# Output projection over four row groups, x transposed one round earlier, and separate banks for the last sums, in an attention and experts kernel

**Trace summary.** How to read it: one execution, slowest core, us unless ns; L and a number is a source line. 1 busy time by engine, 2 the same in 40 slices (tenths; PEclk the granted TensorE clock), 3 DMA queues, 4 the chain that set the end, 5 groups by cost and what they waited for, 6 DMA issues and landing times.

```text
span 659.6 us, 17885 instructions
## 1 busy us (share of the span) xinstructions
PE 515.5 (78%) x7131; PEld 407.9 (62%) x7132; DVE 571.0 (87%) x712; ACT 362.2 (55%) x866; POOL 308.1 (47%) x215
## 2 busy tenths in 40 slices
PE   2998868363665789897989899896989898998544
PEld 2998765141443467676767677775867677775224
DVE  6977999999879999989599989696499999499763
ACT  3875655333333467676656575756556665555360
POOL 3210785888880054444154454344145554446080
PEclk9998958777686799999999898988889998999877
DMA  9998627233449466766487766566277865765898
GB/s 248 342 396 271 230 75 211 70 86 85 97 105 208 103 137 138 141 134 138 104 200 144 151 125 129 123 135 137 65 151 149 171 133 116 141 136 99 253 189 136
DMA packets 89729, 102.24 MB, mean 155 GB/s; under 512 B 6513, under 2 KB 72625, under 8 KB 85809
## 3 DMA queue, kind: packets, MB, share of 16 engines
q0 software_dynamic: 23888, 47.34, 39.3%
q1 hardware_dynamic: 65664, 53.73, 27.9%
q10 hardware_dynamic: 96, 0.03, 0.0%
HBM read 46.39 MB, written 28.47 MB: 113 GB/s over the span
## 4 chain that ended last, share of the span: by engine, by line
PE 40%; DVE 36%; issue 10%; ACT 9%; DMA 4%; ACTq 0%; DVEq 0%
PE part_ps L784 12%; DVE EXY L1056 9%; PE bank L805 7%; PE bank L753 6%; PE bank L815 5%; DVE WW L1042 5%; DVE Bb L1023 5%; DVE EXY L1019 5%; PE bank L764 4%; DVE WW L1066 2%; DMA EXY<-in_L_attn_x 2%; DMA z_dram<-EXY 2%; ACT WW L612 2%; ACT x_bg L563 2%; PE bank L744 2%
## 5 line engine op out<-in xcount | busy, mean ns | idle before, releaser
L454 POOL DMA_INDIRECT z_dram<-XH x72 | 153.8, 2136 | 106.5 <-ACT XH L619 90.3
L784 PE MATMUL part_ps<-EXY,ident 32*32 32x384 f32 x4096 | 134.7, 570 | 58.6 <-DVE OO L1072 58.6
L1056 DVE TENSOR_TENSOR EXY<-EXY,VW 128x2048 f32<-128x2048 f32 x64 | 143.6, 2284 | 0.0
L784 PEld LDWEIGHTS part_ps<-EXY,ident 32*32 32x32 f32 x4096 | 75.7, 111 | 103.4 <-issue 82.4
L655 ACT ACTIVATE parts<-part_ps 128x1536 f32<-128x1536 f32 x32 | 46.4, 1451 | 141.2 <-PE part_ps L784 141.2
L448 POOL DMA_INDIRECT xs_dram<-XH,slot x64 | 99.3, 1552 | 50.5 <-DVE slot L996 31.3
L612 ACT ACTIVATE WW<-bank,WW 128x128 f32<-128x128 f32 x288 | 82.5, 379 | 27.0 <-PE bank L805 27.0
L469 POOL DMA_DIRECT2D EXY<-Bb x29 | 27.7, 955 | 136.1 <-DVE Bb L1023 136.1
L805 PE MATMUL bank<-WW 128*128 128x128 f32 x576 | 81.2, 285 | 11.4 <-ACT WW L612 9.7
L805 PEld LDWEIGHTS bank<-WW 128*128 128x128 f32 x576 | 73.4, 199 | 16.6 <-issue 14.2
L815 PE MATMUL bank<-WW 128*128 x576 | 83.2, 289 | 0.0
(11 more groups left out here) (131 smaller groups left out, 667.2 us busy)
## 6 DMA issues: line engine op xcount, KB each, us to landing
EXY<-Bb POOLq DMA_DIRECT2D x29, 1024.0 KB
WW<-w_dram SPq DMA_DIRECT2D x72, 258.0 KB, 2.8
xs_dram<-Bb POOLq DMA_DIRECT2D x6, 780.0 KB, 10.7
XH<-xs_dram SPq DMA_DIRECT2D x72, 65.0 KB, 2.5
EXY<-in_L_attn_x SPq DMA_DIRECT2D x8, 512.0 KB, 5.6
x_bg<-in_L_attn_x SPq DMA_DIRECT2D x8, 512.0 KB, 6.3
z_dram<-EXY SPq DMA_DIRECT2D x8, 512.0 KB, 7.7
out<-in_L_attn_x SPq DMA_DIRECT2D x8, 512.0 KB, 8.2
```

Source lines behind the costliest of these rows:

```text
L454: pool.indirect_dma_start(out=z_dram, in_=ysb[:, k % NYS, :], in_offset=None, out_offset=bass.IndirectOffsetOnAxis(ap=xs[:, k % NXS, D + 1 ...
L784: ins = pe.matmul(part_ps[cols, i, 0:3 * N], ident[rows, rows], triple(n)[rows, :, key * N:(key + 1) * N], start=(g == 0), stop=(g == H // ...
L1056: ins = dve.tensor_tensor(view(triple(n)[:, ev_at(n) + d, :]), view(triple(n)[:, e_at(n), :]), keys(VW[:, m, d, 0, p0:p0 + HP, :]), ALU.mult)
```

**Timings so far.**

| | before |
|---|---|
| median (lowest, highest) | 659.68 us (659.15, 663.13) |
| profiled execution: time, span | 661.36 us, 659.6 us |
| mean granted TensorE clock | 0.897 |
| busy: VectorE, TensorE, ScalarE, GpSimd | 571.0, 515.5, 362.2, 308.1 us |
| `finish` of one round: L1066, L1067, L1072 | 0.95, 0.42, 0.61 us |
| VectorE busy in 118 to 243, 243 to 360, 360 to 477, 477 to 585, 585 to 660 us | 117.0, 106.1, 93.7, 96.6, 54.2 us |

**Computes.**

```
xn = layernorm(x)
qkvw = xn @ w_qkvw                    # 4 groups of q, k, v, w; head size 2
attn = softmax(q @ k.T * 2**-0.5)     # 16 x 16 heads, per token and group position
s = (attn @ v) * w @ w_out
y = expert(xn);  out_ffn = alpha * y + (1 - alpha) * xn
x = x + s * silu(out_ffn)
```

**Change tried.**

- `project` puts all four row groups of the output projection into one call in q = 1: one in a `work` bank, three in banks 1 to 3 of `part_ps`, which are free between ScalarE's copy and the next additions. The additions of q = 2 wait for the copies of the projection.
- The transposes of the next group's x go from the start of q = 4 to q = 3, behind `sum_quads`; its four normalising parts on ScalarE go from q = 0, 1, 2, 3 to q = 0, 1 and twice in q = 2.
- O is laid out as (q, d, r, head), so that `finish` writes 256 adjacent elements and the transpose of O reads every 16th; w_out's rows are loaded in the matching order, in 16 transfers of which there were 4.
- The 72 expert tiles are spread anew over the rounds 7 to 28.
- The sums of the last three rounds go to the banks of the experts' hidden layer and output; the additions of rounds 30 and 31 no longer wait for `finish(29)` and `finish(30)`. Products with the gate ahead of the last two finishes: 0 and 7, which were 3 and 9.
- In the start phase normalised x has five staging buffers, which were three, and the scale and offset are written to their final place, without two copies per group.

```diff
-FFN = [0] * FFN_AT + [3] * 6 + [4, 3, 3] * 3 + [3, 4, 4, 4, 3, 3, 3]
+FFN = [0] * FFN_AT + [3] + [3, 3, 3, 3, 3, 4, 3, 3] * 2 + [4, 4, 3, 4, 4]
-PROJECT = {1: (0, 1), 3: (2, 3)}
+PROJECT_AT, XT_AT = 1, 3
+NORMALISE = {0: (0,), 1: (1,), 2: (2, 3)}
-PRODUCTS = (3, 9)
+PRODUCTS = (0, 7)
...
-    if q == 4 and not last:
-        uses += [("xT", bg + 1, j) for j in range(4)]
...
+def late_uses(n):
+    if q == XT_AT and bg < NBG - 1:
+        return [("xT", bg + 1, j) for j in range(4)]
+    return [("proj", bg - 1, 0)] if q == PROJECT_AT and bg else []
...
-        O = OO[:, 0:H * D].rearrange("p (h c) -> p h c", h=H)
+        O = OO[:, 0:H * D].rearrange("p (q d r h) -> p q d r h", q=NQ, d=2, h=H)
...
-        sum_ps = part_ps[:, 0, :]
+        sum_bank = [part_ps[:, 0, :]] * (NS - 3) + [hT_ps[:, :], y_ps[:, :], hT_ps[:, :]]
+        proj_bank = [part_ps[:, n, :] for n in range(1, NI)]
...
-                    if q < 4 and not last:
-                        normalise(bg + 1, q)
+                    for part in NORMALISE.get(q, ()) if not last else ():
+                        normalise(bg + 1, part)
...
-                        ins = pe.transpose(dst[:, k * P:(k + 1) * P], O[:, 4 * j + k, :], perm[:, :])
+                        ins = pe.transpose(dst[:, k * P:(k + 1) * P], O[:, :, :, :, 4 * j + k].rearrange("p q d r -> p (q d r)"), perm[:, :])
...
                     pe.wait_ge(part_ready, n)
-                    pe.wait_ge(f_ready, n)
+                    pe.wait_ge(f_ready, min(n, NS - 3))
+                bg, q = divmod(n, NQ)
+                if q == PROJECT_AT + 1 and bg:
+                    pe.wait_ge(proj_ready, bg * NI)
...
-                                if j % 2 == 0:
-                                    even = dst
-                                    continue
-                                pe.wait_ge(wo_in, 16 * NI)
-                                copied("oT", n, 3)
-                                project((even, dst), (j - 1, j))
+                                if kind == "xT":
+                                    fill(kind, n, j, dst)
+                                else:
+                                    pe.wait_ge(wo_in, 16 * 4 * NI)
+                                    copied("oT", n, 3)
+                                    project([dst] + proj_bank, range(NI))
...
-                dve.tensor_copy(RS[:, g * GT:(g + 1) * GT], rs[:, s, :])
-                dve.tensor_copy(NM[:, g * GT:(g + 1) * GT], nm[:, s, :])
-                if g >= 3:
-                    dve.wait_ge(xnT_ps, g * 2 - 4)
-                    dve.wait_ge(xhat_ready, g - 2)
-                    dve.wait_ge(xn_out[s], 16 * (g // 3))
+                if g >= NXN:
+                    dve.wait_ge(xnT_ps, 2 * (g - NXN + 1))
+                    dve.wait_ge(xhat_ready, g - NXN + 1)
+                    dve.wait_ge(xn_out[g % NXN], 16 * (g // NXN))
...
-                dst = O[:, :, i * C + 2 * p0:i * C + 2 * p0 + 2 * HP].rearrange("p h (r d) -> p d r h", d=2)
-                dve.tensor_tensor(dst, osb[:, :, :].rearrange("p d (r h) -> p d r h", h=H),
+                dve.tensor_tensor(O[:, q, :, :, :], osb[:, :, :].rearrange("p d (r h) -> p d r h", h=H),
                                   VW[:, i, :, 1, p0:p0 + HP, :], ALU.mult).then_inc(f_ready, 1)
```

More of the change, by code:

```diff
@@ L37 @@
 FILL = 12
-GT = 8
+GT, NXN = 8, 5
 NG = NT // GT
@@ L93, in step_uses @@
     return uses
-def proj_uses(n):
+def late_uses(n):
     bg, q = divmod(n, NQ)
-    return [("proj", bg - 1, j) for j in PROJECT.get(q, ()) if bg]
+    if q == XT_AT and bg < NBG - 1:
+        return [("xT", bg + 1, j) for j in range(4)]
+    return [("proj", bg - 1, 0)] if q == PROJECT_AT and bg else []
 def tile_uses(n):
@@ L115, in ring_uses @@
         tiles = tile_uses(n)
-        uses += step_uses(n) + tiles[:1] + proj_uses(n) + tiles[1:]
+        uses += step_uses(n) + tiles[:1] + late_uses(n) + tiles[1:]
         if n == START_EXPERTS[0]:
@@ L192, in program @@
         x_st = flat[:, 0:NT * D]
-        xn_st = [v.rearrange("p (k d) -> p k d", k=GT) for v in (flat[:, (NG + n) * G:(NG + n + 1) * G] for n in range(3))]
+        xn_st = [v.rearrange("p (k d) -> p k d", k=GT) for v in (flat[:, (NG + n) * G:(NG + n + 1) * G] for n in range(NXN))]
         xnT_g = QK[:, :, :, :, :, :].rearrange("p a b c r h -> p (a b c r h)")[:, 0:GT * P]
         fill_rows = Bb[:, 0:FILL * RW]
-        b2f, b2r = (flat[0:E, 11 * G + n * D:11 * G + (n + 1) * D] for n in range(2))
-        b2t = [flat[0:E, 12 * G + n * D:12 * G + n * D + D // 2].bitcast(BF16) for n in range(3)]
+        b2f, b2r = (flat[0:E, 13 * G + n * D:13 * G + (n + 1) * D] for n in range(2))
+        b2t = [flat[0:E, 14 * G + n * D:14 * G + n * D + D // 2].bitcast(BF16) for n in range(3)]
         taken = 0
@@ L224, in program @@
         mv = early(6 * GT).rearrange("p (s k n) -> p s k n", s=3, n=2)
-        dev, rs, nm, sq, dev2, rs2 = (early(3 * GT).rearrange("p (s k) -> p s k", s=3) for _ in range(6))
+        dev, sq, dev2, rs2 = (early(3 * GT).rearrange("p (s k) -> p s k", s=3) for _ in range(4))
         bank = [ctx.enter_context(nc.psum_tensor(f"bank{n}", [P, 512], F32)) for n in range(4)]
@@ L243, in program @@
         zeroed, scattered = sems("zeroed", "scattered")
-        xn_out = sems("xn_out0", "xn_out1", "xn_out2")
+        xn_out = [sem(f"xn_out{n}") for n in range(NXN)]
         b2_in, b2_ready, w1_out, x_out, wo_in = sems("b2_in", "b2_ready", "w1_out", "x_out", "wo_in")
@@ L329, in store_xn @@
                 sp.wait_ge(xn_ready, g + 1)
-                sp.dma_start(z_dram[g * GT * P:(g + 1) * GT * P, :].rearrange("(k p) d -> p k d", p=P), xn_st[g % 3])\
-                    .then_inc(xn_out[g % 3], 16)
+                sp.dma_start(z_dram[g * GT * P:(g + 1) * GT * P, :].rearrange("(k p) d -> p k d", p=P), xn_st[g % NXN])\
+                    .then_inc(xn_out[g % NXN], 16)
             for e in range(E):
@@ L368, in _ @@
             for i in range(NI):
-                sp.dma_start(wo[i * Q4:(i + 1) * Q4, :, :], w_out.rearrange("(j c) d -> c j d", c=Q4)).then_inc(wo_in, 16)
+                for half in range(2):
+                    for d in range(2):
+                        at = i * Q4 + half * 2 * HP + d * HP
+                        sp.dma_start(wo[at:at + HP, :, :], w_out.rearrange("(j s r d) n -> s d r j n", s=2, r=HP, d=2)[half, d])\
+                            .then_inc(wo_in, 16)
             for bg in range(NBG):
@@ L477, in _ @@
                     add_score(step + DVE_ADDS)
-            for n in range(3):
-                pool.wait_ge(xn_out[n], 16 * ((NG + 2 - n) // 3))
+            for n in range(NXN):
+                pool.wait_ge(xn_out[n], 16 * ((NG + NXN - 1 - n) // NXN))
             done = 0
@@ L514, in second_norm @@
                 for k in range(GT):
-                    ins = act.activation(xhat[:, g * GT + k, 0:D], xn_st[s][:, k, :], ACT.Copy,
+                    ins = act.activation(xhat[:, g * GT + k, 0:D], xn_st[g % NXN][:, k, :], ACT.Copy,
                                          scale=rs2[:, s, k:k + 1])
@@ L669, in _ @@
                         if m == 0:
-                            for use in proj_uses(bg * NQ + q):
+                            for use in late_uses(bg * NQ + q):
                                 evac(*use, next_bank(*use))
+                                if use[0] == "proj":
+                                    for j in range(1, NI):
+                                        evac("proj", bg - 1, j, proj_bank[j - 1])
                         if m == EXP_BEHIND and (not last or q < NQ - 2):
@@ L704, in group @@
                     for k in range(4):
-                        ins = pe.transpose(work[j][:, k * P:(k + 1) * P], xn_st[s][:, 4 * j + k, :], ident[:, :])
+                        ins = pe.transpose(work[j][:, k * P:(k + 1) * P], xn_st[g % NXN][:, 4 * j + k, :], ident[:, :])
                     ins.then_inc(xnT_ps, 1)
@@ L790, in sum_quads @@
                 pe.wait_ge(part_ready, n + 1)
+                if n == NS - 3:
+                    pe.wait_ge(h_ready, FT * FC)
+                    pe.wait_ge(y_ready, FT + 1)
+                if n == NS - 1:
+                    pe.wait_ge(f_ready, n - 1)
                 for i in range(4):
-                    ins = pe.matmul(sum_ps[i * Q4:(i + 1) * Q4, 0:3 * N], quad[:, :], parts[:, i, :], start=True, stop=True)
+                    ins = pe.matmul(sum_bank[n][i * Q4:(i + 1) * Q4, 0:3 * N], quad[:, :], parts[:, i, :], start=True, stop=True)
                 ins.then_inc(sum_ready, 1)
@@ L888, in _ @@
                             sum_quads(bg * NQ + q)
-                            for kind, n, j in proj_uses(bg * NQ + q):
+                            for kind, n, j in late_uses(bg * NQ + q):
                                 dst = next_bank(kind, n, j)
-                                if j % 2 == 0:
-                                    even = dst
-                                    continue
```

(31 more changed lines are left out.)

**Outcome.** Faster: a run takes 3.5% less time than it did.

The changed kernel takes 638.24 us (median of 4 runs, 636.63 to 639.06). The ratio to the kernel before is 0.9651 with a 95% interval of 0.9611 to 0.9691: 22.8 us or 3.5% faster than the kernel before, which took 661.04 us in the same comparison (median of 4 runs, 659.15 to 663.13; the 659.68 above is that of three of them). The forecast was 623 us, with a range of 611 to 637. The profiled execution took 639.06 us with a span of 637.3 us.

A forecast was written before the change was run, and what follows sets the result against it. VectorE was taken to bound the rounds, standing still only for late sums from TensorE. Waits -25, finish -5, start -4.5, end -4 and +2 for a wait already counted gave -36, to 623 us, range 611 to 637.

The forecast's parts named there:

- TensorE's lateness bounds the rounds, and about 25 us of waits go: Rounds: VectorE waits 49.1 us in 11 waits for late sums from TensorE; 24 are left, so -25 us.
- The move of the x transposes is the centre of it: Three q = 4 rounds: VectorE's wait of 6.96 us falls to about 1.8 with the transposes a round earlier.
- All four row groups take the time of two, so q = 1 stays as long: Output projection: four row groups use separate rows and take the time of two; q = 1 stays as long, q = 3 becomes lighter.
- VectorE stands still only where the sums come late, so nothing else comes on the path in group 0: Rounds between finishes: VectorE has about 15.65 us of own work and stands still only for late sums, 49.1 us.
- The start loses 3.9 us of staging wait and the small copies, -4.5: Start phase: the 3.9 us wait for a staging buffer and sixteen small copies go, -4.5 us.
- The finish is 0.2 us shorter, -5: Finish: adjacent writes take 0.61 us towards 0.42, about 0.2 times two dozen rounds that VectorE bounds, -5 us.
- The end gains 4 us less 2: End: additions no longer wait 5.08 us for a finish, -4 left behind silu; 2 taken off for a wait counted above.

**Why it became faster, and why by less than forecast.**

**The main cause** is the single call of the output projection. TensorE is nearly full in the rounds with experts (117.7 of 131.8 us busy in group 2), and VectorE, which bounds the kernel otherwise, stood still 49.1 us for its sums. With the projection alone put back into two calls through the ring of `work` banks, the kernel took 660.08 us (ratio 0.9981, 0.9958 to 1.0005) against 638.24: without the single call nothing of the gain is left. That includes the three extra banks, which were not tried apart from it. The call also needs its company: with the old spread of expert tiles alone put back the kernel took 646.47 us, with the transposes of x alone 644.51. The new tiles alone, put into the kernel before, gave nothing (659.37 us). A call over two row groups occupied TensorE for 4.93 us with the bank waits around it, two for 9.9; the single call takes 5.97, so 3.9 are saved in each of three groups, about 12 of the 22 us by this estimate. It also lets the experts end earlier, 4 us ahead of the third last finish instead of at it, so that the loads for silu no longer hold up the last sums (5.64 us of wait against 11.96); from finish 29 to the end that is 5.5 us. The remainder lies in group 2, which also had the lower granted clock with two calls, 0.93 against 0.99, and for the same 1827 matmuls 10.8 us more of busy time on TensorE, where group 1 had 2.8 more; its causes are not separated. The clock is not the whole: the fastest run with two calls took 656.25 us at a mean clock of 0.902, the fastest of the changed kernel 636.63 us at 0.901. Whether a single call alone, put into the kernel before, would give the whole was not tried.

Point by point:

- *TensorE's lateness bounds the rounds, and about 25 us of waits go.* Right, and in size too: up to finish 29 the waits for sums fell from 46.2 to 22.4 us, -23.8.
- *The move of the x transposes is the centre of it.* Its mechanism was right, with 6.96 us of wait in round 12 down to 1.62, but it was given too much weight. Put back alone it cost 6.3 us (ratio 0.9782); with two calls kept it is worth nothing (660.08 against 660.02 us). Beside a single call it takes 4.4 and 5.2 us from the waits of rounds 12 and 20, beside two calls only 1.2 and 2.4, and in group 0 it costs 4 to 6 us either way. So it pays where the single call has cleared the round that it moves into. The difference between 6.3 us and nothing is not much larger than the spread of the runs; the waits of single rounds in the traces support it.
- *All four row groups take the time of two, so q = 1 stays as long.* The matrix part does: in two variants of the changed kernel, with the transposes of x put back and with the scatters spread, one call of four groups ran through without a pause and took 3.85 us, as the 3.84 of two groups. But the call stopped for 1.77, 2.04 and 0.74 us, and the wait of round 10 rose from 1.77 to 3.61 us. The Trainium skill, "TensorEngine Tiling (Array Packing)", section Key Properties, says that different tiles can load weights and multiply in parallel; the trace agrees, with four row groups in steps of 0.11 us.
- *VectorE stands still only where the sums come late, so nothing else comes on the path in group 0.* This step failed, and it is the largest miss: the wait for adds was put at nothing and grew by 8.2 us, of the 14 us between the forecast sum and the measured one. Group 0 became 4.38 us longer. In the kernel before, TensorE's lateness in round 4 (4.69 us) hid that GpSimd needs about 17.9 us for nine scatters and an add, where VectorE's round takes 15.6; with that lateness gone, VectorE waits 9.9 us for adds queued behind scatters, before 1.73. With seven scatters between adds instead of nine that wait vanished and group 0 took 133.14 us for 136.97, yet the kernel took 636.12 us (ratio 0.9638, 0.9575 to 0.9702, against 0.9651), since the experts' first rows then came later and one round waited 8.34 us. So the wait was shown to be the queue's, and most of it was not to be had by this reordering.
- *The start loses 3.9 us of staging wait and the small copies, -4.5.* It lost 0.71. The staging wait is gone, and behind it VectorE waits 1.85 and 3.74 us for ScalarE, whose copies of the routing scores end only 0.7 us earlier (55.5 for 56.2 us): the start runs at ScalarE's and TensorE's pace.
- *The finish is 0.2 us shorter, -5.* The instruction is (0.61 to 0.42 us), but it overlaps its neighbours and a round went from 15.66 to 15.57 us: some 2.4 us in all, what is left of the stretch from finish 0 to 29 after the waits (-18.0 + 23.8 - 8.2).
- *The end gains 4 us less 2.* From finish 29 on it gained 3.57. The additions of rounds 30 and 31 do start earlier, and the copy of the last sums stands behind silu on ScalarE, as forecast.

The sum of the profile's stretches is -22.3 us: -0.7 start, -23.8 waits for sums, +8.2 waits for adds, -2.4 finishes, -3.6 end. The forecast was -36 us (its terms add up to -36.5). The step that failed is the sum for the early stretches: start and group 0 were taken at the full price of the wait removed, without looking at the engine that would be late next. In its place the runs showed 8.2 us of new waits behind GpSimd's queue in group 0 and a start that gained 0.7 us instead of 4.5; the finishes gave 2.4 instead of 5.

**What to carry to other kernels.**

When one engine waits for another, list who would be next: a removed wait is worth only the distance to the second latest producer, here GpSimd's queue in group 0 and ScalarE in the start. On a nearly full engine look for work that occupies it twice for what it can do once (two row groups out of four), and test parts in pairs, since a move that needs room gives little until something else makes the room. Work that ends ahead of the last rounds can count a second time, if loads at the end wait for it.

**What the runs showed of the hardware.**

**A dense call can outrun its instructions.** The changed kernel and the three variants that keep the single call (old transposes, old tiles, scatters spread) have twelve such calls between the rounds. Nine of them paused, for up to 2.1 us. Of 24 calls over two row groups, in the kernel before and in three variants, three paused, for 0.34, 0.47 and 0.81 us. All twelve pauses follow a transfer on the instruction queue: TensorE resumes 2.2 to 2.4 us after the transfer starts. The transfer of the pause above (268.87 to 270.64), in the DMA view of 268 to 269 us (packets, MB, share of 16 engines):

```profile
q8 instruction: 1, 0.02, 6.0%
```

A single call without a pause has 256 records, weight loads and matmuls together, in 3.85 us, a call of two groups 128 in 3.84. That TensorE ran out of instructions is inferred from this agreement in time. That a pause costs time on the path can be read from the call ahead of round 18: with a pause of 2.04 us in it the round waited 4.08 us in the changed kernel, and in two variants with the same tiles and no pause there it waited 1.40 and 1.71 us. The Trainium skill, "Runtime: NRT & Kernel Launch", section Instruction fetch mechanics, says that instructions arrive in blocks of 16 KiB, 256 instructions; the profile agrees, 59 packets and 0.97 MB on this queue. The section also says that fetching is hidden because dispatch is slower; by that rule the pauses would not be there, and here one held the call up for 2.04 us.

**A scatter of GpSimd can take twice as long beside a busy VectorE.** Timeline of the kernel before, where VectorE stands until 187.48, scatters and the operations of VectorE after it:

```profile
184.01 0.96 POOL L448 DMA_INDIRECT xs_dram<-XH,slot  x1 [0.30 <-issue]
185.27 0.95 POOL L448 DMA_INDIRECT xs_dram<-XH,slot  x1 [0.30 <-issue]
186.53 0.96 POOL L448 DMA_INDIRECT xs_dram<-XH,slot  x1 [0.30 <-issue]
187.48 0.96 DVE L1066 RECIPROCAL WW<-part_ps 128x128 f32<-128x128 f32 x1 [4.69 <-PE part_ps L792]
```

The changed kernel in the same stretch, where VectorE does not stand for sums:

```profile
183.90 2.29 DVE L1036 TENSOR_TENSOR EXY<-QK 128x2048 f32<-128x2048 f32 x1
...
184.66 2.35 POOL L454 DMA_INDIRECT xs_dram<-XH,slot  x1 [0.30 <-issue]
...
187.31 0.96 POOL L454 DMA_INDIRECT xs_dram<-XH,slot  x1 [0.30 <-issue]
...
188.39 2.29 DVE L1040 TENSOR_TENSOR Bb<-QK 128x2048 f32<-128x2048 f32 x1 [2.21 <-DMA EXY<-Bb]
188.58 2.94 POOL L454 DMA_INDIRECT xs_dram<-XH,slot  x1 [0.30 <-issue]
...
191.82 0.96 POOL L454 DMA_INDIRECT xs_dram<-XH,slot  x1 [0.30 <-issue]
191.85 0.69 DVE L1059 TENSOR_TENSOR WW<-WW 128x512 f32<-128x512 f32 x1
```

A scatter takes 0.96 us while VectorE stands, in the changed kernel too (187.31), and 1.9 to 2.9 beside its operations of 2.3 us. The 64 scatters took 99.3 us before and 103.7 after, so it seems that taking a wait from VectorE slowed the queue that it waits for next. The Trainium skill, "SBUF — State Buffer", section SBUF: two separate sides, says that the two engines share a pair of ports under an exclusive lock, held for an instruction, which a VectorE operation with two SBUF inputs takes against a GpSimd operation that reads SBUF. The durations beside the operations of 2.3 us agree with that. The scatter at 191.82 does not: it ran beside shorter operations, also with both inputs in SBUF (0.69 us the first), and took 0.96 us. No run separated the lock from other causes.
